# A copy of transposed probabilities goes from VectorE to ScalarE, and two weight pieces go behind the mixed copies

## The chip, the cores and the metric

The kernel runs on all 8 NeuronCores of one Trainium2 chip, each on its own half of one of four batches, with no traffic between the cores. The time is that of the slowest core, in microseconds (us) on the device.

## The reference, cut to what matters

One layer with two branches that share a normalised input:

```python
xn = layernorm(x)                                     # x: [4, 4096, 1024], no affine part
x  = x + attn(xn) + ffn(xn)

# attn: 16 heads of 64; each query sees the 128 positions up to itself
local  = softmax(q k^T / 8 within the window) v
pooled = mean of xn over chunks of 64 positions       # 64 latents
remote = softmax(rq rk^T / 8 over earlier chunks) rv @ rout_w     # 4 heads of 64
gate   = sigmoid(local @ gl_w + remote_h @ gr_w)
attn   = (gate * local + (1 - gate) * remote_h) @ out_w

# ffn: weights rounded to -1, 0, 1 times their mean absolute value,
# activations rounded to 8 bits by row
ffn = down(silu(gate(xn)) * up(xn))                   # 1024 -> 4096 -> 1024
```

A ternary weight needs the mean absolute value of its whole matrix before any element can be rounded. So each core reads the three matrices (96 half slabs of 128 x 1024) once for their absolute sums; the down matrix is rounded from a second reading inside the attention stage, gate and up in the stage after it.

## The kernel before

Each core has 2048 rows, in 16 tiles of 128. The program has three stages with a barrier of all engines between them: normalisation and transposes (0 to about 165 us), attention (to about 622), feed-forward. Each engine runs a list of instructions written out by hand; engines meet by counting semaphores. The change lies in the attention stage: `act_attn` (ScalarE) and `dve_attn` (VectorE), opposite `pe_attn` (TensorE) and `sp_attn` (the DMA queue).

The attention stage has 17 rounds, t = 0 to 16; a round does the attention of tile t, prepares K and V of tile t + 2 and Q of tile t + 1, and finishes the gate and the output projection of tile t - 1. The local scores of a tile come in two halves, and each half in two head groups, so a round has head groups g = 0 to 3. Of a group:

- `row_max(t, g)`, VectorE, takes the maximum of the scores from PSUM; `exps(t, g)`, ScalarE, four exponentials into P.
- `p_turn(t, g)`, TensorE, transposes P into PSUM bank 4 (eight 128 x 128 blocks); `pt_copy(t, g)`, VectorE, copies that bank into PT (128 x 1024, bf16); `values(t, g)`, TensorE, multiplies PT with the values into bank 5; `values_copy(t, g)`, ScalarE, takes bank 5 out into AVs.

Order on TensorE in round t: scores of half 0, latent scores; first K chunk (bank 7); wait for the latent scores to be read (`lsub`); second K chunk (bank 6); `p_turn(0)`; first Q chunk; `p_turn(1)` (which waits for `pt_copy(0)`); `values(0)`; scores of half 1; the sum of local and remote parts of tile t - 1 transposed into banks 6 and 7 ("the transposed sum"); `values(1)`; latent transposes; second Q chunk; output projection; `p_turn(2)`; first V chunk (bank 7, line 642); remote half 0; `p_turn(3)`; `values(2)`; remote half 1 (line 707), which waits for `v_copy` of bank 7; second V chunk (bank 6), which waits for the copy of remote half 0, `r_copy(0)`; `values(3)`; latent query chunk.

Order on VectorE: gate of tile t - 1 in small steps around `row_max(0)` (line 1091 is the first that waits for ScalarE's exponential of the gate, line 1249); maximum and subtraction of the latent scores (line 1112 gives `lsub`); `row_max(1)`; K copy; clips 2 and 3 of round t - 1; product with the gate; `pt_copy(0)`; K copy, Q copy; `pt_copy(1)`; latent row sum and normalisation; `row_max(2)`, `row_max(3)`; Q copy; output copies; `pt_copy(2)`; clip 0 (`wd_clips(t, 0, 1)`, line 1053); V copy (line 925); `r_copy(0)` (line 1043); `pt_copy(3)`; `r_copy(1)`; clip 1; V copy; latent query copy.

Beside all this ScalarE works through eight weight pieces of 512 KB a round, `piece(t, 0)` to `piece(t, 7)`, in four buffers. By the table SPLIT a round has either eight absolute sums (line 1210), or four of them and four pieces of the down matrix that ScalarE rounds (line 1215) and VectorE then clips to -1, 0, 1:

```python
SPLIT = [(8, 0)] * 6 + [(4, 4)] * 7 + [(8, 0), (4, 4), (8, 0)]
```

SP issues the transfers in order (line 626). The transfer of piece p waits until the buffer of piece p - 4 is free: when it was an absolute sum, after ScalarE's sum, otherwise after VectorE's clip. Between rounds SP also issues one tile of x for the output copies; the queue of GpSimd issues the write of the attention result (`attn_scr`), once a round after the output copies.

Of the kernel before, what the change touches and what calls it, by code (L numbers as in the profile page):

```python
# [10 lines left out]
BF16 = mybir.dt.bfloat16  # L11
# [29 lines left out]
def build_nc():  # L41
# [46 lines left out]
    def NEXT(name, shape, dt):  # L88
        off = cursor[0]
        cursor[0] = (off + nbytes(shape, dt) + 31) // 32 * 32  # L90
        return AT(name, shape, dt, off)
# [48 lines left out]
    PT = NEXT("PT", [128, 2, 8, 128], BF16)  # L140
# [66 lines left out]
    pb = [psum[:, 512 * i:512 * i + 512] for i in range(8)]  # L207
# [4 lines left out]
    def sem(name):  # L212
        return es.enter_context(nc.semaphore(name))
# [343 lines left out]
    t_mm = sem("t_mm")  # L557
    pt_evac = sem("pt_evac")
    a_mm = sem("a_mm")
# [23 lines left out]
    def s_view(p):  # L583

        return psum[:, 1024 * p:1024 * p + 1024].rearrange(
            "p (b h j) -> p h b j", b=2, h=4)
# [14 lines left out]
    def slab_ints(buf):  # L601

        return buf.bitcast(I16).rearrange(
            "p (n two) -> p n two", two=2)[:, :, 0]
# [297 lines left out]
    def dve_attn(e):  # L902
# [56 lines left out]
        def row_max(t, g):  # L959
            e.wait_ge(s_mm, 2 * t + g // 2 + 1)  # L960
            e.tensor_reduce(out=smax[:, g % 2, :], in_=s_view(g % 2),  # L961
                            axis=AX.XY, op=Alu.max,
                            negate=True).then_inc(mx_done, 1)

        def pt_copy(t, g):
            e.wait_ge(t_mm, 4 * t + g + 1)
            if 4 * t + g >= 2:
                e.wait_ge(a_mm, 4 * t + g - 1)
            e.tensor_copy(PT[:, g % 2, :, :].rearrange("p a n -> p (a n)"),
                          pb[4].bitcast(BF16)).then_inc(pt_evac, 1)  # L970
# [89 lines left out]
        for t in range(NT + 1):  # L1060
# [71 lines left out]
                k_copy(pb[6], 1, t + 2)  # L1132
                q_copy(pb[7], 0, t + 1)
            if now:
                pt_copy(t, 1)

                e.wait_ge(lexp, t + 1)
                e.reduce_sum(lr[:, :], lsf[:, :, :],
                             axis=AX.X).then_inc(lstep, 1)
                e.wait_ge(lstep, 2 * t + 1)  # L1140
                e.reciprocal(out=lm[:, :], in_=lr[:, :]).then_inc(lstep, 1)
                e.wait_ge(lstep, 2 * t + 2)
                if t == 0:
                    e.tensor_scalar(out=lm[:, :], in0=lm[:, :],
                                    scalar1=bins[:, 1:2], scalar2=None,
                                    op0=Alu.mult).then_inc(gstep, 1)
                    gs += 1
                    e.wait_ge(gstep, gs)
                else:
                    e.wait_ge(lt_mm, t)  # L1150
                e.tensor_tensor(
                    out=lpb[:, :].rearrange("p (h l) -> p h l", h=4),
                    in0=lsf[:, :, :], in1=lm[:, :].unsqueeze(2).broadcast_to(
                        [128, 4, 64]), op=Alu.mult).then_inc(lnorm, 1)
                row_max(t, 2)
                row_max(t, 3)
                e.wait_ge(lt_mm, t + 1)
                if prev:
                    e.wait_ge(rq_mm, t + 2)
                e.tensor_copy(lpT[:, :, :].rearrange("p a n -> p (a n)"),  # L1160
                              pb[4].bitcast(BF16)[:, 0:256]
                              ).then_inc(lt_evac, 1)
# [40 lines left out]
    def act_attn(e):  # L1203
        def piece(t, k):
            p = 8 * t + k
            buf = slabA[:, p % 4, :]
            e.wait_ge(ab_in[p % 4], 16 * (p // 4 + 1))
            if k < SPLIT[t][0]:
                idx = ABS0[t] + k
                e.activation(out=buf, in_=buf, func=AFT.Abs,  # L1210
                             accum_out=absS[:, idx:idx + 1]
                             ).then_inc(abs_done, 1)
            else:
                e.wait_ge(wd_scale, 1)
                e.activation(out=slab_ints(buf), in_=buf, func=AFT.Copy,
                             scale=wsc[:, 0:1]).then_inc(wd_round, 1)

        def exps(t, g):
            n = 4 * t + g
            e.wait_ge(mx_done, n + 1)  # L1220
            if n >= 2:
                e.wait_ge(t_mm, n - 1)
            for i in range(4):
                inst = e.activation(  # L1224
                    out=P[:, g % 2, i, :].rearrange("p (b j) -> p b j", b=2),
                    in_=s_view(g % 2)[:, i, :, :], func=AFT.Exp,
                    bias=smax[:, g % 2, i:i + 1], scale=1.0)
            inst.then_inc(ex_done, 1)

        def values_copy(t, g):  # L1230
            e.wait_ge(a_mm, 4 * t + g + 1)
            if g == 0 and t >= 1:
                e.wait_ge(m1_done, t)
            h0 = 8 * (g // 2) + g % 2
            e.copy(AVs[:, h0:h0 + 7:2, :],
                   pb[5][:, 0:264].rearrange("p (i c) -> p i c", i=4)
                   ).then_inc(a_evac, 1)

        e.wait_ge(rvo_mm, 1)
        for b in range(4):  # L1240
            inst = e.copy(RVO[:, b // 2, 512 * (b % 2):512 * (b % 2) + 512],
                          pb[b][:, :])
        inst.then_inc(rvo_ready, 1)
        for t in range(NT + 1):
            now = t < NT
            prev = t >= 1
            if prev:
                e.wait_ge(z_gate, t)
                e.activation(out=et[:, :], in_=zt[:, :], func=AFT.Exp,
                             scale=-1.0).then_inc(e_gate, 1)  # L1250
            if now:
                exps(t, 0)
                e.wait_ge(lsub, t + 1)
                e.activation(out=lsf[:, :, :], in_=lsf[:, :, :],
                             func=AFT.Exp).then_inc(lexp, 1)
                exps(t, 1)
                piece(t, 0)
                piece(t, 1)
                values_copy(t, 0)
            if prev:  # L1260
                for half in range(2):
                    e.wait_ge(mt_mm, 2 * t - 1 + half)
                    if half == 0 and t >= 2:
                        e.wait_ge(o_mm, 2 * (t - 1))
                    e.copy(mixT[:, 4 * half:4 * half + 4, :].rearrange(  # L1265
                        "p a n -> p (a n)"),
                        pb[6 + half][:, :]).then_inc(mt_evac, 1)
            if now:
                values_copy(t, 1)
                exps(t, 2)  # L1270
                exps(t, 3)
                piece(t, 2)
                piece(t, 3)
                piece(t, 4)
                values_copy(t, 2)
                piece(t, 5)
                values_copy(t, 3)
                piece(t, 6)
                piece(t, 7)
# [296 lines left out]
    def vector_program(e):  # L1576
        dve_ln(e)
        stage_end(e, dve_done)
        stage_start(e, 1)
        dve_attn(e)  # L1580
        stage_end(e, dve_done)
        stage_start(e, 2)
        dve_ffn(e)

    def scalar_program(e):
        act_ln(e)
        stage_end(e, act_done)
        stage_start(e, 1)
        act_attn(e)
        stage_end(e, act_done)  # L1590
        stage_start(e, 2)
        act_ffn(e)
# [142 lines left out]
```

## Time and profile before

| | before |
|---|---|
| median of 3 runs | 1411.29 us |
| lowest and highest | 1407.11, 1494.58 us |
| profiled execution, its own time | 1409.8 us |
| its span on the slowest core, core 2 | 1408.3 us |
| spans of the other cores | 1387.4 to 1406.9 us |
| mean granted TensorE clock by core | 0.927 to 0.938 |

The profile is of one execution. Its span runs from the first to the last instruction of core 2; the execution's own time has 1.5 us more around it. The rows below are all of core 2. PE is TensorE's matmuls, DVE is VectorE, ACT is ScalarE, SPq is the DMA queue of SyncE.

### The profile page before, as it was taken

To read this page: it belongs to the slowest core of one execution; us is meant where nothing else is said; L and a number is where in the kernel's file an instruction comes from. 1 tells how busy PE (TensorE), PEld (TensorE's weight loads), DVE (VectorE), ACT (ScalarE), POOL (GpSimd) and SP (SyncE) were. 2 spreads that over 40 slices of the span, in tenths; PEclk is the share of its full clock that TensorE was granted. 3 is DMA by queue.
4 is the path that set the end of the run, shared out by engine and by line. 5 is a ranking of instruction groups with operands and counts; after the bars stand their busy time and mean duration, and the time that the engine had idled before them with its cause. 6 is when DMAs were issued, how large, how long until landed. Compare 5 with 4: busy or idle time off the path is not lost.

```text
span 1408.3 us, 24968 instructions; the slowest of 8 cores (1387.4 to 1408.3 us)
## 1 busy us (share of the span) xinstructions
PE 1171.6 (83%) x9088; PEld 653.3 (46%) x9088; DVE 720.3 (51%) x1316; ACT 613.9 (44%) x961; POOL 150.1 (11%) x150
## 2 busy tenths in 40 slices
PE   0523588999999999824886999999999999999987
PEld 0212266776767667511333444444444444444443
DVE  4567566777878877624565333334333343333321
ACT  1647426776777776717785422122221122221300
POOL 1284000100101001000000000000000000000010
PEclk9755699999999999856799999999999999999999
DMA  9995514757566666539893011011110111100010
GB/s 211 218 227 176 169 55 156 255 182 238 199 191 214 211 211 223 175 106 317 252 297 125 1 38 38 1 38 38 38 38 5 34 38 38 38 31 1 31 60 30
DMA packets 54728, 174.14 MB, mean 124 GB/s; under 512 B 6352, under 2 KB 8656, under 8 KB 54608
## 3 DMA queue, kind: packets, MB, share of 16 engines
q1 hardware_dynamic: 43488, 145.28, 32.4%
q0 software_dynamic: 11120, 27.27, 8.0%
q8 instruction: 75, 1.23, 0.4%
q14 instruction: 45, 0.37, 0.1%
HBM read 162.03 MB, written 20.97 MB: 130 GB/s over the span
## 4 chain that ended last, share of the span: by engine, by line
PE 68%; DMA 9%; DVE 9%; ACT 6%; issue 6%; SPq 1%; DVEq 0%; ACTq 0%; POOLq 0%; POOL 0%; PEldq 0%; PEld 0%
PE psum L1516 14%; PE psum L1518 14%; PE psum L1529 8%; PE psum L1531 8%; PE psum L634 5%; DMA xb<-x_own 5%; PE psum L642 4%; PE psum L846 4%; ACT slab L1367 3%; DMA slab<-wu_l 2%; PE psum L689 2%; PE psum L1504 2%; PE psum L678 1%; PE psum L699 1%; DMA xb<-x_other 1%
## 5 line engine op out<-in xcount | busy, mean ns | idle before, releaser
L1516 PE MATMUL psum<-WG,XQ 128*128 128x512 fp8e4 x1024 | 396.4, 387 | 54.6 <-DVE WU L1411 53.1
L1518 PE MATMUL psum<-WU,XQ 128*128 128x512 fp8e4 x1024 | 396.2, 387 | 0.0
L1377 ACT ACTIVATE sg_sb<-psum,gsc 128x512 f32<-128x512 f32 x128 | 87.3, 683 | 450.0 <-PE psum L1516 450.0
L1529 PE MATMUL psum<-WD,xh 128*128 128x512 fp8e4 x512 | 197.3, 385 | 6.4 <-DVE yb L1464 6.4
L1531 PE MATMUL psum<-WD,xh 128*128 128x512 fp8e4 x512 | 197.4, 386 | 0.0
L1434 DVE SCALAR_TENSOR_TENSOR H<-psum,usc,sg_sb 128x512 f32<-128x512 f32 x128 | 95.9, 749 | 191.4 <-ACT sg_sb L1377 191.4
L1516 PEld LDWEIGHTS psum<-WG,XQ 128*128 128x128 bf16 x1024 | 101.6, 99 | 180.4 <-issue 67.3
L1518 PEld LDWEIGHTS psum<-WU,XQ 128*128 128x128 bf16 x1024 | 101.6, 99 | 121.5 <-issue 8.4
L634 PE MATMUL psum<-XN,Wqkv 128*128 128x128 bf16 x2112 | 133.4, 224 | 25.8 <-DVE lsf L1112 23.0
L1423 DVE TENSOR_SCALAR xh<-psum 128x1024 bf16<-128x1024 f16 x64 | 41.5, 687 | 218.7 <-PE psum L1504 218.6
L634 PEld LDWEIGHTS psum<-XN,Wqkv 128*128 128x128 bf16 x2112 | 124.8, 100 | 31.3 <-issue 31.0
L1224 ACT ACTIVATE P<-psum,smax 128x256 bf16<-128x256 f32 x256 | 98.9, 495 | 26.6 <-DVE smax L961 25.9
L1210 ACT ACTIVATE slabA<-slabA 128x1024 f32<-128x1024 f32 x96 | 102.1, 1093 | 6.5 <-DMA slabA<-wd_l 3.4
L1367 ACT ACTIVATE slab<-slab,wsc 128x1024 int16<-128x1024 f32 x64 | 85.5, 1421 | 26.6 <-DMA slab<-wg_l 24.9
L1439 DVE TENSOR_REDUCE hmax<-H 128x1 f32<-128x512 f32 x128 | 87.8, 686 | 13.6 <-DVE H L1434 0.5
L1529 PEld LDWEIGHTS psum<-WD,xh 128*128 128x128 bf16 x512 | 50.7, 99 | 68.9 <-issue 10.2
L1531 PEld LDWEIGHTS psum<-WD,xh 128*128 128x128 bf16 x512 | 50.7, 99 | 62.0 <-issue 3.3
L961 DVE TENSOR_REDUCE smax<-psum 128x4 f32<-128x1024 f32 x64 | 76.6, 1218 | 2.6 <-PE psum L678 1.1
L1564 POOL DMA_DIRECT2D y<-yb x16 | 9.2, 572 | 596.8 <-DVE yb L1464 596.8
L1385 ACT ACTIVATE H<-H,sh_t 128x1024 f32<-128x1024 f32 x64 | 67.9, 1136 | 5.5 <-DVE sh_t L1455 5.5
L642 PE MATMUL psum<-Wqkv,XN 128*128 128x512 bf16 x272 | 63.9, 379 | 0.0
L846 PE MATMUL psum<-Wout,mixT 128*128 128x512 bf16 x256 | 60.6, 393 | 1.3 <-ACT mixT L1265 1.3
(161 smaller groups left out, 1408.8 us busy)
## 6 DMA issues: line engine op xcount, KB each, us to landing
slabA<-wd_l SPq DMA_DIRECT2D x64, 512.0 KB, 6.2
slabA<-wg_l SPq DMA_DIRECT2D x32, 512.0 KB, 6.2
slabA<-wu_l SPq DMA_DIRECT2D x32, 512.0 KB, 6.6
slab<-wg_l SPq DMA_DIRECT2D x32, 512.0 KB, 6.9
slab<-wu_l SPq DMA_DIRECT2D x32, 512.0 KB, 6.5
xb<-x_own SPq DMA_DIRECT2D x16, 512.0 KB, 22.5
xb<-x_other SPq DMA_DIRECT2D x16, 512.0 KB, 7.9
xres<-x_own SPq DMA_DIRECT2D x16, 512.0 KB, 8.0
```

The costliest lines, as they stand in the source:

```text
L634: inst = e.matmul(bank[:, 128 * oc:128 * oc + 128], Wqkv[:, kk, c0:c0 + 128], XN[:, j, kk, :], start=(kk == 0), stop=(kk == 7))
L642: inst = e.matmul(bank[:, :], XN[:, j, kk, :], Wqkv[:, kk, c0:c0 + 512], start=(kk == 0), stop=(kk == 7))
L846: inst = e.matmul(pb[7 - half][:, :], mixT[:, kk, :], Wout[:, kk, 512 * half:512 * half + 512], start=(kk == 0), stop=(kk == 7))
L1210: e.activation(out=buf, in_=buf, func=AFT.Abs, accum_out=absS[:, idx:idx + 1]).then_inc(abs_done, 1)
L1224: inst = e.activation(out=P[:, g % 2, i, :].rearrange("p (b j) -> p b j", b=2), in_=s_view(g % 2)[:, i, :, :], func=AFT.Exp, bias=smax[:, ...
L1367: e.activation(out=slab_ints(buf), in_=buf, func=AFT.Copy, scale=wsc[:, 1 + (idx % 8) // 4: 2 + (idx % 8) // 4]).then_inc(slab_round, 1)
L1434: e.scalar_tensor_tensor(out=hp, in0=pb[2 + i % 2][:, :], scalar=usc[:, t:t + 1], in1=sg_sb[:, i % 2, :], op0=Alu.mult, op1=Alu.mult).then ...
L1439: e.reduce_max(hmax[:, 8 * t + nt:8 * t + nt + 1], hp, axis=AX.X, apply_absolute_value=True).then_inc(hmax_ready, 1)
L1516: gi = e.matmul(bg[:, :], XQ[:, t % 4, kk, :], WG[:, nt, kk, :], start=(kk == 0), stop=(kk == 7))
L1518: ui = e.matmul(bu[:, :], XQ[:, t % 4, kk, :], WU[:, nt, kk, :], start=(kk == 0), stop=(kk == 7))
L1529: e.matmul(pd[:, 0:512], xh[:, k % 2, kc, :], WD[:, kc, 0:512], start=(kc == 0), stop=(kc == 31))
L1531: inst = e.matmul(pd[:, 512:1024], xh[:, k % 2, kc, :], WD[:, kc, 512:1024], start=(kc == 0), stop=(kc == 31))
```

## The change

VectorE no longer makes the copy of head group 1; ScalarE makes it, behind the exponentials of groups 0 and 1 and before the values copy of group 0, with the same waits and the same signal. Pieces 0 and 1 of the round, which stood in that place on ScalarE, go behind the two copies of the transposed sum (mixT, line 1265) and before `values_copy(t, 1)`. Every other order stays.

```diff
@@ dve_attn
             if now:
-                pt_copy(t, 1)
 
                 e.wait_ge(lexp, t + 1)
                 e.reduce_sum(lr[:, :], lsf[:, :, :],
@@ act_attn
+        def pt_copy_act(t):
+
+            e.wait_ge(t_mm, 4 * t + 2)
+            if t >= 1:
+                e.wait_ge(a_mm, 4 * t)
+            e.copy(PT[:, 1, :, :].rearrange("p a n -> p (a n)"),
+                   pb[4].bitcast(BF16)).then_inc(pt_evac, 1)
+
@@
                 exps(t, 1)
-                piece(t, 0)
-                piece(t, 1)
+                pt_copy_act(t)
                 values_copy(t, 0)
             if prev:
                 for half in range(2):
@@
                         pb[6 + half][:, :]).then_inc(mt_evac, 1)
             if now:
+                piece(t, 0)
+                piece(t, 1)
                 values_copy(t, 1)
                 exps(t, 2)
                 exps(t, 3)
```

## Rows read from the trace of the kernel before

**Rows 1.** Windows: us, busy (count) of PE, PEld, DVE, ACT, POOL, clock, DMA, GB/s

```profile
225.00:245.00 20.00, 16.98 (x200) 13.14 (x201) 12.98 (x24) 14.27 (x34) 2.53 (x2) 0.91 0.51 160
...
274.23:298.96 24.73, 23.56 (x321) 17.25 (x318) 18.26 (x35) 17.49 (x41) 2.49 (x2) 1.00 0.62 206
373.58:399.01 25.43, 23.77 (x322) 17.30 (x320) 20.65 (x39) 18.47 (x37) 2.49 (x2) 1.00 0.66 204
```

**Rows 2.** Timeline of TensorE, 382 to 397: start, us, instruction, idle before

```profile
383.04 0.61 PE L689 MATMUL psum<-identb,P 128*128 128x128 bf16 x8 [0.48 <-DVE PT L969]
...
391.97 0.61 PE L689 MATMUL psum<-identb,P 128*128 128x128 bf16 x8
...
395.30 0.59 PE L707 MATMUL psum<-RVO,lpT 128*128 128x512 bf16 x2
395.90 1.46 PE L642 MATMUL psum<-Wqkv,XN 128*128 128x512 bf16 x6
```

**Rows 3.** Timeline of ScalarE, 380 to 393

```profile
380.95 1.08 ACT L1210 ACTIVATE slabA<-slabA 128x1024 f32<-128x1024 f32 x1
...
384.32 0.38 ACT L1235 COPY AVs<-psum 128x264 f32<-128x264 f32 x1 [1.17 <-PE psum L699]
386.00 1.07 ACT L1265 CAST mixT<-psum 128x512 bf16<-128x512 f32 x2 [1.31 <-PE psum L822]
...
390.09 1.14 ACT L1210 ACTIVATE slabA<-slabA 128x1024 f32<-128x1024 f32 x1
...
392.17 1.51 ACT L1215 ACTIVATE slabA<-slabA,wsc 128x1024 int16<-128x1024 f32 x1
```

**Rows 4.** Timeline of VectorE, 374 to 400

```profile
384.00 0.68 DVE L969 COPY PT<-psum 128x1024 bf16<-128x1024 bf16 x1
...
393.79 0.78 DVE L1053 TENSOR_SCALAR WD<-slabA 128x1024 fp8e4<-128x1024 int16 x1 [0.25 <-ACT slabA L1215]
394.48 0.67 DVE L925 TENSOR_TENSOR vext<-psum,vb 128x512 bf16<-128x512 f32 x1
395.08 0.67 DVE L1043 TENSOR_TENSOR rem<-psum,routb 128x512 f32<-128x512 f32 x1
```

**Rows 5.** Groups of ScalarE, 0 to 170: count, busy, mean ns, idle before

```profile
L395 ACT COPY XN<-psum 128x1024 bf16<-128x1024 bf16 x17 | 15.9, 1014 | 1.2 <-PE psum L455 1.2
```

**Rows 6.** Timeline of all engines, 292.4 to 302, around piece 7 of round 3

```profile
292.43 0.33 SPq L626 DMA_DIRECT2D slabA<-wd_l  x1
...
299.73 1.06 ACT L1210 ACTIVATE slabA<-slabA 128x1024 f32<-128x1024 f32 x1 [0.24 <-DMA slabA<-wd_l]
...
300.79 0.20 ACT L1249 ACTIVATE et<-zt 128x16 f32<-128x16 f32 x1
...
301.79 0.17 DVE L1091 TENSOR_SCALAR et<-et 128x16 f32<-128x16 f32 x1
```

**Rows 7.** Line 626, transfers issued at 292.4, 317.2 and 282.8

```profile
DMA to landing us min/median/max: 7.2/7.2/7.2
...
DMA to landing us min/median/max: 6.0/6.0/6.0
...
DMA to landing us min/median/max: 3.6/3.6/3.6
```

**Rows 8.** Timeline of ScalarE, 323 to 325.5, piece 7 of round 4

```profile
324.12 1.04 ACT L1210 ACTIVATE slabA<-slabA 128x1024 f32<-128x1024 f32 x1
```

**Rows 9.** The chain that ended last, 590 to 612

```profile
597.38 6.76 DMA slabA<-wu_l
```

**Rows 10.** Timeline of TensorE, 226 to 234 and 276 to 284

```profile
227.99 2.39 PE L634 MATMUL psum<-XN,Wqkv 128*128 128x128 bf16 x32 [3.32 <-DVE lsf L1112]
...
233.64 0.56 PE L689 MATMUL psum<-identb,P 128*128 128x128 bf16 x7
...
279.02 1.95 PE L634 MATMUL psum<-XN,Wqkv 128*128 128x128 bf16 x32 [1.09 <-DVE lsf L1112]
...
283.04 0.61 PE L689 MATMUL psum<-identb,P 128*128 128x128 bf16 x8
```

## The prediction, made before the change was run

> **What bounds the kernel now.** The change lies in the attention stage alone, so I read that stage round by round. The table of busy time over windows [rows 1] holds one round of each kind, from one round's first score matmul to the next one's (t = 3 and t = 7). In both TensorE is busy for some 23.6 of 25 us; VectorE and ScalarE have 5 to 7 us of idle time each, at full granted clock. A round of the first kind (all eight weight pieces are absolute sums) takes 24.73 us; rounds 1 to 5, 13 and 15 are of this kind after round 0. A round of the second kind (four sums, then four pieces that are rounded and clipped) takes 25.43 us; there are eight, t = 6 to 12 and 14. Since TensorE runs nearly without a gap, an edit pays or costs only by what it does to a wait of TensorE, and the question is how much slack stands between the moved ScalarE work and TensorE.
>
> ScalarE's rows of t = 7 [rows 3] show that slack. It idles 1.17 us before the first values copy and 1.31 us before the mixed copies. From 386.00, where the mixed copies begin, to piece 4, which begins at 392.17, there is no idle time: mixed copies, values copy, eight exponentials, pieces 2, 3, 4. VectorE's rows [rows 4] show who is behind piece 4: the clip of it begins at 393.79 after 0.25 us of waiting for ScalarE, then come the V copy at 394.48 and the remote copy at 395.08. TensorE's second remote matmul waits for that V copy (395.30), and its next V chunk waits for that remote copy, which ends at 395.75, and begins at 395.90 [rows 2]. So ScalarE's piece 4 is within about 0.05 us of being TensorE's bound in each of the eight rounds.
>
> **The change part by part.** (1) VectorE loses one copy of a full bank, 0.68 us [rows 4]. Behind it stand the latent row sum, the normalisation and two row maxima, all up to 0.7 us earlier. None of them is what TensorE is late for there: values of head group 1 and the latent transposes come after the mixed transposes, and their inputs are there. Gain: zero.
>
> (2) ScalarE gains the same copy. The nearest row is ScalarE's own copy of the same shape from PSUM in the first stage, 1.01 us [rows 5]. The transposes that it waits for begin at 383.04 and take 0.61 [rows 2], so it runs from about 383.7 to 384.75, where the old one ran 384.00 to 384.68. The values copy behind it begins at some 384.7 instead of 384.32 and ends at 385.1, still before the mixed copies' input at 386.00 [rows 3]. TensorE wants both only behind its mixed transposes, whose first half is what ScalarE waits for at 386.00. The copy fits into the two idle stretches that lose their filling when the pieces leave. Cost: zero; if the copy took over 2.2 us it would begin to delay TensorE. What is queued behind its new wait on ScalarE is that values copy and the mixed copies, nothing else before 386.
>
> (3) Pieces 0 and 1 leave 380.95, where they filled ScalarE's wait for TensorE, and go behind the mixed copies. Pieces without a wait follow each other by 1.04 us (390.09 to 392.17 is two), so everything from the values copy of group 1 to piece 4 comes 2.08 us later. Exponentials 2 and 3 then end at about 391.0 and 392.4; TensorE turns the first of them at 391.97 [rows 2] and the second behind the V chunk that follows, so both are covered, the first by 1.0 us. Piece 4 is not covered: clip at 395.87 instead of 393.79, V copy, remote copy, V chunk all behind it. With the 0.05 to 0.1 us of slack the price is **2.0 us a round, eight rounds, 16.0 us**. The bounds are 1.9 and 2.1. Nothing later in the round gives it back: ScalarE itself catches up, but TensorE's V chunk is what sets the next round's start.
>
> (4) In the rounds of the first kind no clip waits, and the price comes through the DMA queue. SP issues the transfer of piece 6 when piece 2 has been summed and that of piece 7 when piece 3 has. In round 3 the transfer of piece 7 is issued at 292.43, takes 7.2 us, and ScalarE waits 0.24 us for it (299.73); behind it stands the gate's exponential at 300.79, and behind that VectorE's gate chain at 301.79, which also waits for its row maximum [rows 6, 7]. The exponential ends at 300.99, and with some 0.1 us for the release the gate could have gone at 301.10: slack 0.69. With the issue 2.08 later the gate is late by 2.08 - 0.69 = 1.4 us, and the latent scores, hence TensorE's second K chunk, with it. In round 4 the same transfer takes 6.0 us and lands 0.9 us before ScalarE takes it up at 324.12 [rows 7, 8]; there the price is 0.2. I take 1.0, because of the six such transfers (rounds 1 to 5 and 13) four took 6.6 to 6.9, nearer to the dear end: **6 rounds by 1.0 is 6.0 us**, bounds 1.2 and 8.4. In the second kind of round this path costs nothing more, since the round itself is 2 us longer.
>
> (5) Pieces 0 and 1 also release the transfers of pieces 4 and 5, issued some 6 us later, at about 388.2 and 389.2 in the frame of t = 7. SP's queue holds them back in order, and pieces 6 and 7 behind them. The transfer of piece 4 of round 3, issued at 282.8 with the queue empty, took 3.6 us [rows 7]; so it lands at 391.8, wanted at 394.2. No cost; at 7.2 us, the dearest row, it would land 1.2 us late.
>
> (6) Tail: round 15 ends with the chain running through the transfer of piece 7, 597.38 for 6.76 us, then the gate, and all of the last output projection behind it [rows 9]. Issued 2.08 later it costs **2.1 us** (1.0 if it lands faster, since its long flight overlaps a write that is then over). Round 0 has no mixed copies and waits for its row maximum at the new place of the pieces; zero.
>
> (7) TensorE's clock. Where TensorE had waited 3.32 us for the latent scores at 227.99, the K chunk, the transposes and the Q chunk after it took 5.65 us to the next transposes (233.64); in round 3, after 1.09 us, they took 4.02 [rows 10]. The mean granted clock from 225 to 245 is 0.91, in round 3 it is 1.00 [rows 1]. One fall to the lower of the two levels, 1.2 instead of 2.4 GHz, costs 1.6 us. The new waits are about 2.1 to 2.5 us, between those two. I take one fall: **1.6 us**; bounds none and fourteen (22 us).
>
> Sum: 16.0 + 6.0 + 2.1 + 1.6 = 25.7 us. The profiled execution took 1409.8 us by its own time, 1.5 under the median 1411.3; 1409.8 + 25.7 = 1435.5, forecast **1436 us**, 1.8% slower. Bounds of the terms without the clock: 15.2 + 1.2 + 1.0 = 17.4 (1427) and 16.8 + 8.4 + 2.1 = 27.3 (1437); two or three falls of the clock make it 1442.
>
> **Rivals.** A: faster, because VectorE is the bound. If the 0.68 us taken from VectorE reached TensorE in every round and ScalarE's slack swallowed the pieces, the stage would be 16 x 0.68 = 10.9 us shorter: 1399. It decides from the point where VectorE's queue, not ScalarE's, is late at the clip. For it: VectorE is the busier of the two (20.65 against 18.47 us of a round [rows 1]). Against it: VectorE waits 0.25 us for ScalarE at just that clip [rows 4]. The Trainium skill (Perfetto Trace Analysis, section Optimizing Scalar/DVE Operations) says that offloading from VectorE to ScalarE makes sense if VectorE is saturated; by that rule with 20.65 of 25.43 us it gains little, and the trace agrees in that VectorE has idle time. Chance 0.05.
>
> B: the delay is mostly absorbed. Some row that I call tight is not (the clips shorten, the earlier row maxima let ScalarE start its exponentials sooner), and only half of part 3 and little of part 4 arrive: 8 + 2 + 2 = 12, 1422. Against it: the exponentials follow the mixed copies without idle time, so an earlier maximum brings nothing. Chance 0.14.
>
> C: the clock falls in most rounds, 10 to 14 times 1.6 on top of 24.1: 1450 to 1456. For it: the new waits return in each round at the same place; the low stretch at 227.99 followed such a wait for latent scores. Against it: the waits in the second kind of round come in two parts, broken by a remote matmul. The Trainium skill (TensorE: Matmul & The Clock Gate, section HAM oscillation — how this bites in real kernels) tells of kernels in which every turn of a loop pays this; the run after will show whether this one does. Chance 0.13. D: the later transfers of pieces 4 and 5 land late, 1.2 us in fourteen rounds, on top: 1452. Against it: the 3.6 us row [rows 7]. Chance 0.05.
>
> **How the numbers follow.** My own case has 0.63, from 1427 to 1442. Range: 1420 to 1452; below it lie A and the low end of B, above it half of C. Two per cent (1439.5, about what a measurement of this kernel can tell from no change) cuts my own case at its upper quarter: 0.16 of it and all of C and D are slower, 0.34. Faster by over 2% would need 1383, more than A gives: 0.01. Within: 0.65.
>
> **What the profile after would show.** Rounds of the second kind at about 27.4 us, a VectorE wait of over 2 us for ScalarE ahead of the first clip, a TensorE wait of about 2 us before the second remote matmul; rounds of the first kind at 25.0 to 26.2, with a growing TensorE wait for the latent scores; a ScalarE copy of 1.0 us; the round's two first pieces after the mixed copies. Wrong would be: second kind still at 25.4 (the clip had slack), or first kind unchanged (transfers land faster), or a granted clock in the stage well below 1.

## The result, and the profile after

The changed kernel takes 1445.9 us, median of 4 runs (1441.4 to 1447.1), against 1409.2 for the kernel before: a ratio of 1.0263, 95% interval 1.0224 to 1.0301. One execution of before (1494.58 us) was in a slower state, in which the cores of one die show a lower clock, and the ratio leaves it out. The forecast was 1436 in a range of 1420 to 1452. The range held the time, near its upper end; my own case (1427 to 1442) and its 1.8% did not, and the loss is more than the two per cent to which I had given 0.34.

The profiled execution of after took 1446.9 us; its slowest core is core 4, and all rows of after are of that core. Line numbers near the edit have moved: the sums are L1209, the rounding pieces L1214, the new copy L1234, the values copy L1242, the gate's exponential L1256, the mixed copies L1271. The page's first line:

```profile
span 1445.3 us, 24968 instructions; the slowest of 8 cores (1418.5 to 1445.3 us)
```

**A round of the second kind.** ScalarE's timeline in round 7 of after, which answers to [rows 3]:

```profile
403.04 1.01 ACT L1234 COPY PT<-psum 128x1024 bf16<-128x1024 bf16 x1 [2.71 <-PE psum L689]
...
405.25 1.07 ACT L1271 CAST mixT<-psum 128x512 bf16<-128x512 f32 x2 [0.92 <-PE psum L822]
406.21 1.07 ACT L1209 ACTIVATE slabA<-slabA 128x1024 f32<-128x1024 f32 x1
...
413.50 1.51 ACT L1214 ACTIVATE slabA<-slabA,wsc 128x1024 int16<-128x1024 f32 x1
```

Piece 4 begins 8.25 us after the mixed copies, where it was 6.17: 2.08 later. The copy takes 1.01 us, and ScalarE still waits 0.92 us between the values copy behind it and the mixed copies. VectorE's and TensorE's timelines of the same round, which answer to [rows 4] and [rows 2]:

```profile
415.11 0.69 DVE L1053 TENSOR_SCALAR WD<-slabA 128x1024 fp8e4<-128x1024 int16 x1 [2.34 <-ACT slabA L1214]
415.72 0.68 DVE L925 TENSOR_TENSOR vext<-psum,vb 128x512 bf16<-128x512 f32 x1
```

```profile
416.55 0.59 PE L707 MATMUL psum<-RVO,lpT 128*128 128x512 bf16 x2 [1.88 <-DVE vext L925]
417.15 1.89 PE L642 MATMUL psum<-Wqkv,XN 128*128 128x512 bf16 x8
```

VectorE waits 2.34 us for piece 4 where it waited 0.25, and TensorE waits 1.88 us for the V copy behind it.

**A round of the first kind.** The last two pieces of round 3, all engines; they fall into the first 5 us of round 4, which starts at 305.47, and answer to [rows 6]:

```profile
306.75 1.06 ACT L1209 ACTIVATE slabA<-slabA 128x1024 f32<-128x1024 f32 x1 [1.79 <-DMA slabA<-wd_l]
...
309.23 1.06 ACT L1209 ACTIVATE slabA<-slabA 128x1024 f32<-128x1024 f32 x1 [1.34 <-DMA slabA<-wd_l]
...
310.29 0.20 ACT L1256 ACTIVATE et<-zt 128x16 f32<-128x16 f32 x1
...
310.59 0.17 DVE L1091 TENSOR_SCALAR et<-et 128x16 f32<-128x16 f32 x1 [2.21 <-ACT et L1256]
```

ScalarE waits for the transfers of pieces 6 and 7, the gate's exponential stands behind them, and VectorE waits 2.21 us for it. TensorE's second K chunk of round 4 then waits 3.40 us for the latent scores, where it waited 1.09 in before:

```profile
312.55 1.95 PE L634 MATMUL psum<-XN,Wqkv 128*128 128x128 bf16 x32 [3.40 <-DVE lsf L1112]
```

The transfer of piece 7 of round 3, line 626, answers to [rows 7]; below it that of piece 7 of round 1, issued at 242.5:

```profile
L626 SPq DMA_DIRECT2D slabA<-wd_l x1: 327/327/327, 301.0 to 301.0; - x1
...
DMA to landing us min/median/max: 8.1/8.1/8.1
...
DMA to landing us min/median/max: 9.4/9.4/9.4
```

TensorE's timeline at the start of round 3, behind the late gate of round 2, answering to [rows 10]:

```profile
283.63 3.57 PE L634 MATMUL psum<-XN,Wqkv 128*128 128x128 bf16 x32 [2.41 <-DVE lsf L1112]
```

After a wait of 2.41 us for the latent scores the K chunk takes 3.57 us where it took 1.95. The table of windows for after: round 3, round 8, rounds 2 to 6 together, rounds 7 to 12 together (columns as in [rows 1]; the granted clock is the third number from the end). Below it stands one row of the kernel before on its core 4, for its rounds 2 to 6 and the first 0.3 us of round 7:

```profile
277.53:305.47 27.94, 25.17 (x321) 18.86 (x318) 17.93 (x34) 18.42 (x41) 2.49 (x2) 0.94 0.63 197
420.26:447.69 27.43, 23.89 (x322) 17.35 (x318) 20.07 (x38) 19.18 (x38) 2.49 (x2) 1.00 0.62 192
...
246.97:392.72 145.75, 125.53 (x1583) 93.93 (x1581) 91.04 (x175) 93.02 (x204) 12.47 (x10) 0.93 0.60 188
392.72:557.74 165.02, 143.34 (x1897) 104.05 (x1894) 120.37 (x228) 115.39 (x223) 14.93 (x12) 1.00 0.60 192
```

```profile
243.93:368.46 124.53, 118.38 (x1585) 86.73 (x1583) 93.11 (x181) 88.83 (x199) 12.46 (x10) 1.00 0.70 213
```

Where the time went, core 4 of after against core 2 of before (span 1408.3), by the starts of the rounds: rounds 7 to 12 took 165.0 against 152.9 us, 12.1 for six rounds, 2.0 each; rounds 2 to 6 took 145.75 against 124.1, 21.6 more, of which 2.0 is the clip's price in round 6; round 14 took 30.2 against 24.8, 5.4 more, again with 2.0 of the clip; round 13 took 25.4 in both, as the gate that its piece 7 makes late is the one of round 14. So the clip cost 16.1 us in eight rounds, and the late gates 23.0 us in the six rounds that they reach (2 to 6 and 14). The rest of the program is 2.1 us shorter, which makes the 37.0 between the two spans.

The 23.0 us can be split by what TensorE did. Its waits for the latent scores in these six rounds grew from 6.7 to 20.5 us, 13.8 more. Its busy time in them grew from 141.6 to 150.9 us, and 9.0 of these 9.3 are matmuls that ran at the lower clock; the other 0.3 us come with the clip's wait, at full clock too. Five of the six rounds have a mean granted clock of 0.89 or 0.94; round 4, with its wait of 3.40 us, has 1.00. Core 4 is also the dearest of the eight: its six rounds took 175.9 us, those of the other cores of the same execution 162.5 to 173.0, against 148.9 in before. In single rounds from 7 to 12 the clock fell on some of the others, as in round 9 of core 2:

```profile
440.38:469.45 29.07, 25.54 (x322) 18.34 (x319) 20.06 (x38) 19.90 (x38) 2.49 (x2) 0.94 0.60 203
```

### The profile page after: what moved, and what is told of

The parts are those of the page before. It is cut to its first block, busy times and chain, and to the rows that moved or that the text cites. A ratio compares the mean times of both kernels' runs of the same rounds, so it can differ in the third digit from the quotient of the medians.

```text
span 1445.3 us, 24968 instructions; the slowest of 8 cores (1418.5 to 1445.3 us)
## 1 busy us (share of the span) xinstructions
PE 1179.1 (82%) x9088; PEld 660.7 (46%) x9088; DVE 715.9 (50%) x1300; ACT 627.3 (43%) x977; POOL 150.3 (10%) x150
## 4 chain that ended last, share of the span: by engine, by line
PE 57%; ACT 12%; DMA 12%; DVE 9%; issue 8%; SPq 1%; DVEq 0%; ACTq 0%; POOLq 0%; POOL 0%; PEldq 0%; PEld 0%
PE psum L1524 13%; PE psum L1526 13%; PE psum L1537 8%; PE psum L1539 8%; DMA xb<-x_own 4%; PE psum L634 4%; ACT P L1223 3%; ACT slabA L1209 3%; ACT slab L1375 3%; DMA slab<-wu_l 2%; PE psum L642 2%; PE psum L1512 2%; DMA slabA<-wd_l 1%; DMA slabA<-wu_l 1%; DMA slabA<-wg_l 1%
## 5 line engine op out<-in xcount | busy, mean ns | idle before, releaser
L634 PE MATMUL psum<-XN,Wqkv 128*128 128x128 bf16 x2112 | 139.7, 229 | 38.9 <-DVE lsf L1112 35.8
L634 PEld LDWEIGHTS psum<-XN,Wqkv 128*128 128x128 bf16 x2112 | 130.9, 103 | 43.9 <-issue 43.6
L1209 ACT ACTIVATE slabA<-slabA 128x1024 f32<-128x1024 f32 x96 | 102.2, 1089 | 22.1 <-DMA slabA<-wd_l 11.5
L1375 ACT ACTIVATE slab<-slab,wsc 128x1024 int16<-128x1024 f32 x64 | 85.7, 1420 | 25.6 <-DMA slab<-wg_l 23.7
L1537 PEld LDWEIGHTS psum<-WD,xh 128*128 128x128 bf16 x512 | 50.7, 99 | 68.8 <-issue 10.1
## 6 DMA issues: line engine op xcount, KB each, us to landing
xb<-x_own SPq DMA_DIRECT2D x16, 512.0 KB, 23.7
```

The lines of the kernel that those rows point to most:

```text
L634: inst = e.matmul(bank[:, 128 * oc:128 * oc + 128], Wqkv[:, kk, c0:c0 + 128], XN[:, j, kk, :], start=(kk == 0), stop=(kk == 7))
L1209: e.activation(out=buf, in_=buf, func=AFT.Abs, accum_out=absS[:, idx:idx + 1]).then_inc(abs_done, 1)
L1375: e.activation(out=slab_ints(buf), in_=buf, func=AFT.Copy, scale=wsc[:, 1 + (idx % 8) // 4: 2 + (idx % 8) // 4]).then_inc(slab_round, 1)
L1537: e.matmul(pd[:, 0:512], xh[:, k % 2, kc, :], WD[:, kc, 0:512], start=(kc == 0), stop=(kc == 31))
```

## The experiments

Times are medians, ratios are to the kernel before on the same chip. Rows of an experiment are of its slowest core.

**e1 and e2: each half of the change alone.** e1 has the copy on ScalarE, and pieces 0 and 1 in their old place ahead of it; e2 has the old copy and the moved pieces.

```diff
 # e1, against after                      # e2, against before
+                piece(t, 0)             -                piece(t, 0)
+                piece(t, 1)             -                piece(t, 1)
                 pt_copy_act(t)                           values_copy(t, 0)
                 values_copy(t, 0)        ... mixed copies ...
 ... mixed copies ...                    +                piece(t, 0)
-                piece(t, 0)             +                piece(t, 1)
-                piece(t, 1)                              values_copy(t, 1)
```

Expected of e1: 

> The copy of head group 1 is made by ScalarE, but pieces 0 and 1 keep their old place, ahead of it. Theory (the moved pieces cost everything, the copy nothing): the copy ends about 0.9 us before the mixed copies need ScalarE, rounds of 24.7 and 25.4 us, the time of before, 1409 us, within 3. Rival (the copy itself, 1.0 us on ScalarE for 0.68 on VectorE, delays the values copy and the mixed copies): each round longer by 0.3 us or more, 1414 to 1420. Rival (VectorE was the bound): up to 10 us faster.

Expected of e2: 

> The copy stays on VectorE; pieces 0 and 1 alone go behind the mixed copies. Theory: the whole loss of the change, 1443 to 1449, with rounds of the second kind at 27.4. Rival (copy and move cost together): 1420 to 1435.

Measured: e1 1408.6 us, ratio 1.000 (0.9987 to 1.0012). e2 1443.9 us, ratio 1.0245 (1.0212 to 1.0277), whose interval overlaps that of after. ScalarE's timeline in e1, round 7:

```profile
379.97 1.07 ACT L1209 ACTIVATE slabA<-slabA 128x1024 f32<-128x1024 f32 x1
...
381.77 1.01 ACT L1234 COPY PT<-psum 128x1024 bf16<-128x1024 bf16 x1 [0.64 <-PE psum L689]
382.68 0.39 ACT L1242 COPY AVs<-psum 128x264 f32<-128x264 f32 x1
383.98 1.07 ACT L1273 CAST mixT<-psum 128x512 bf16<-128x512 f32 x2 [0.92 <-PE psum L822]
```

The copy fits between two waits for TensorE, 0.64 us before it and 0.92 after the values copy, even with the pieces in place. It costs nothing and brings nothing that can be measured (0.1% either way); the move of the two pieces is the whole loss.

**e3 and e4: the move in one kind of round.** The new place holds only where the condition does; elsewhere the pieces stand ahead of the copy.

```diff
 # e3, first kind; e4 has SPLIT[t][1] > 0 in this place and == 0 in the other
+                if SPLIT[t][1] > 0:
+                    piece(t, 0)
+                    piece(t, 1)
                 pt_copy_act(t)
 ...
-                piece(t, 0)
-                piece(t, 1)
+                if SPLIT[t][1] == 0:
+                    piece(t, 0)
+                    piece(t, 1)
```

Expected of e3: 

> As after, but pieces 0 and 1 have the new place only in the rounds with eight sums (t = 0 to 5, 13, 15) and the old one in the eight others. Theory: the second kind of round is back at 25.4, so the time is that of after less 8 by 2.0, some 1430 (1425 to 1433); the rest of the loss, 16 to 24 us, is the late transfer of piece 7, the late gate and falls of the clock. Rival (the clip path is the whole loss): 1410 to 1414.

Expected of e4: 

> As after, but the new place only in the eight rounds with four sums and four rounded pieces (t = 6 to 12 and 14). Theory: 8 by 2.0 on top of before, 1425 (1423 to 1428), rounds of the first kind at 24.7. Rival (loss spreads by the clock into all rounds): 1435 or more.

Measured: e3 1421.6 us, ratio 1.0107 (1.0075 to 1.0139); e4 1427.8 us, ratio 1.0142 (1.0113 to 1.0171). Windows of e3: round 4, of the first kind, and round 8, of the second:

```profile
300.76:330.98 30.22, 26.17 (x322) 19.88 (x319) 17.94 (x34) 18.40 (x41) 2.49 (x2) 0.89 0.58 177
412.42:437.84 25.42, 23.76 (x321) 17.31 (x318) 20.14 (x38) 19.33 (x38) 2.49 (x2) 1.00 0.63 203
```

Both kinds lose by themselves. In e3 rounds 7 to 12 are back at 25.4 to 25.8, and single rounds of the first kind take up to 30.2 us at a granted clock of 0.89. Rounds 6 and 14, of the second kind but with a gate that a round of the first kind has made late, take 27.6 and 28.5. e3 is 3 us under its expected interval: the two parts, 1.1 and 1.4%, make 2.5 together against 2.6 of after. e4 kept to the theory's interval.

**e5, e6, e7: cut each link.** If piece 7's transfer costs by holding the gate, and piece 4 by holding the V copy, an order in which nothing urgent stands behind either should bring the time back without moving the two pieces.

```diff
 # e5, against after, ScalarE            # e6, against after, VectorE
             if now:                                   pt_copy(t, 2)
                 exps(t, 0)              -                wd_clips(t, 0, 1)
+            if prev:                    ...
+                piece(t - 1, 7)                          r_copy(1, t)
+            if now:                     -                wd_clips(t, 1, 2)
 ...                                     +                wd_clips(t, 0, 2)
                 piece(t, 6)
-                piece(t, 7)             # e7: both
```

Expected of e5: 

> As after, but piece 7 of a round goes behind the first exponentials of the next, so neither the gate nor those exponentials wait for its transfer. Theory (in rounds of the first kind the loss is the gate held up by the transfer of piece 7): those rounds are back near 24.8 us, those of the second kind stay at 27.4, and the last gate comes some 3 us earlier: 1421, within 1418 to 1427. Rival (late transfers hurt elsewhere, for instance at pieces 4 to 6): 1435 or more.

Expected of e6: 

> As after, but VectorE makes clip 0 behind the second remote copy, together with clip 1, so the V copy and the remote copy don't wait for ScalarE's piece 4. Theory: the wait ahead of the V copy is gone, but the late piece 7 then holds the gate in this kind of round too, which the 2 us had hidden: rounds of the second kind between 25.4 and 27.5, 1430 to 1442. Rival (the clip alone was the price there): 25.4 in all eight, 1425 to 1430. Rival (VectorE's clip was not on the path): 1445.

Expected of e7: 

> As after, with both edits: clip 0 late and piece 7 behind the next first exponentials. Theory (these two links carry the whole loss): back at the time of before or slightly under it, 1403 to 1413. Rival (something else of the move costs too): 1418 or more.

Measured: e5 1428.9 us, ratio 1.0156 (1.0132 to 1.018); e6 1436.9, ratio 1.0209 (1.0174 to 1.0245); e7 1408.1, ratio 0.9996 (0.9976 to 1.0016). Windows of e5, round 3 and round 9; of e6, rounds 9 and 10; of e7, rounds 3 and 8:

```profile
275.67:300.68 25.01, 23.55 (x321) 17.26 (x318) 17.76 (x34) 17.93 (x41) 2.49 (x2) 1.00 0.67 211
434.19:461.61 27.42, 23.88 (x321) 17.33 (x318) 20.07 (x38) 19.31 (x38) 2.49 (x2) 1.00 0.61 194
```

```profile
433.43:461.35 27.92, 25.02 (x322) 18.60 (x319) 20.22 (x38) 19.41 (x38) 2.49 (x2) 0.94 0.57 191
461.35:487.34 25.99, 23.71 (x321) 17.27 (x318) 20.09 (x38) 18.86 (x37) 2.48 (x2) 1.00 0.60 206
```

```profile
272.02:297.03 25.01, 23.45 (x319) 17.24 (x318) 17.76 (x34) 18.36 (x41) 2.49 (x2) 1.00 0.68 210
397.10:422.48 25.38, 23.61 (x320) 17.27 (x319) 20.00 (x38) 18.71 (x37) 2.49 (x2) 1.00 0.64 209
```

e5 brings the first kind back to 25.0 and leaves the second at 27.4; it is 2 us over its interval. Three of its second-kind rounds took 28.4 to 29.5 at a granted clock of 0.94, and a fourth 28.1 at full clock. In e6 the clip no longer holds TensorE, and the late gate takes its place: in 14 of its rounds VectorE waits for the gate's exponential, up to 2.1 us, and these rounds take 25.0 to 29.3. With both, the loss is gone although pieces 0 and 1 stand where the change put them. By the ratios e5 alone saves 1.1% against after and e6 alone 0.5%, both together 2.7%, more than the sum: each link hides a part of the other. What e6 saves is within the noise, as its interval overlaps that of after. In e7 the transfer of piece 7 of round 3 still takes 8.1 us; nothing urgent stands behind it. Line 626 there:

```profile
DMA to landing us min/median/max: 8.1/8.1/8.1
```

**e9 and e11: does the late gate reach TensorE by the latent scores?** Against after, on VectorE, the maximum and subtraction of the latent scores and `row_max(1)` stand ahead of the gate's steps; e11 also moves clips 2 and 3.

```diff
                 row_max(t, 0)
+            latent maximum, subtraction (lsub); row_max(t, 1)      # e9, e11
             gate steps (line 1091 and on)
-            latent maximum, subtraction (lsub); row_max(t, 1)
             k_copy(pb[7], 0, t + 2)
+            pt_copy(t, 0)                                          # e11
-            wd_clips(t - 1, 2, 4)                                  # e11
             gate product (m1)
+            wd_clips(t - 1, 2, 4)                                  # e11
-            pt_copy(t, 0)                                          # e11
```

Expected of e9: 

> As after, but on VectorE the maximum and subtraction of the latent scores and the second row maximum stand ahead of the gate's steps, so a late gate doesn't hold back the latent scores that TensorE waits for. Theory (the late gate reaches TensorE by the latent scores): 1.0 to 1.7 us less in each of the six rounds with a late gate, and fewer falls of the clock: 1432, within 1425 to 1440. Rival (it reaches TensorE as much by the first exponentials, which stand behind piece 7 on ScalarE): 1441 to 1446.

Expected of e11: 

> As e9 (after, with the latent scores ahead of the gate's steps), but clips 2 and 3 stand behind the gate product, and the copy of head group 0 ahead of it. In e9 the first of these clips began while GpSimd's product of the gate and the remote part ran, and took 2.07 us instead of 0.68, and rounds of the second kind took 30.5 us. Theory (that clip was held until GpSimd's product ended): every clip at 0.68 to 0.70 again, TensorE's 2.4 us wait for the copy of head group 0 gone, rounds of the second kind at 26.5 to 27.5, 1424 to 1432. Rival (the rounds of e9 are long for another reason, the order of latent scores and gate): 1441 or more.

Measured: e9 1450.5 us, ratio 1.029 (1.027 to 1.031), outside both intervals; e11 1417.2, ratio 1.0052 (1.0025 to 1.008), 7 us better than expected. Windows of e9, rounds 3 and 9:

```profile
276.31:302.34 26.03, 23.87 (x321) 17.28 (x318) 19.15 (x34) 17.55 (x41) 2.49 (x2) 1.00 0.68 207
443.54:473.99 30.45, 25.69 (x321) 18.25 (x318) 21.46 (x38) 19.58 (x38) 2.49 (x2) 0.94 0.51 166
```

In the first kind the theory held for most of the loss: 25.5 to 26.1 us on this core, all at full clock, where after has up to 30.6. In part the rival held too: TensorE now waits there up to 1.1 us for the first exponentials, which stand behind piece 7, and up to 1.15 for the copy of head group 0. In the second kind something new costs 3 us. The timeline of all engines in round 9 of e9 shows it:

```profile
449.44 1.89 POOL L1300 TENSOR_TENSOR m<-rem,gb 128x1024 bf16<-128x1024 f32 x1 [14.97 <-DVE gb L1111]
449.82 2.07 DVE L1053 TENSOR_SCALAR WD<-slabA 128x1024 fp8e4<-128x1024 int16 x1
```

The gate's steps now come right ahead of clip 2, so GpSimd's product begins 0.4 us before that clip, and the clip ends 0.56 us after GpSimd does. The copy of head group 0 stands behind the clip, and TensorE waits 2.4 us for it; the clock falls too (0.94). In e11 no clip meets it, all 32 take 0.68 to 0.70, and rounds of the second kind take 26.7. Line 1053 in e11:

```profile
L1053 DVE TENSOR_SCALAR WD<-slabA x32: 678/684/695, 367.9 to 594.7; 128x1024 fp8e4<-128x1024 int16 x32
```

**e8 and e10: a version that beats both.** e8 is e1 with piece 7 late as in e5 and VectorE's order of e11. e10 adds the late clip of e6.

Expected of e8: 

> A version meant to beat both: before, with the copy of head group 1 on ScalarE behind the pieces, piece 7 behind the next first exponentials, the maximum and subtraction of the latent scores and the second row maximum ahead of the gate's steps on VectorE, the copy of head group 0 ahead of the gate product, and clips 2 and 3 behind that product. Theory: TensorE's wait for the latent scores (1.1 us a round) and for the first copy (0.5 us in the second kind) go, and 3 us at the end: 1385 to 1395. Rival (ScalarE's or the transfers' own cycle of about 24 us becomes the bound): 1398 to 1405.

Expected of e10: 

> The new order of e8, with clip 0 behind the second remote copy. Theory (in e8 clip 0 again holds the V copy, TensorE waits 0.45 us for it): rounds of the second kind from 25.5 to 24.6 us, 1392, within 1388 to 1396. Rival (ScalarE's queue, in which the rounding pieces are 0.4 us longer each, is the bound there): unchanged, 1398 to 1401.

Measured: e8 1399.8 us, ratio 0.9937 (0.9918 to 0.9956), by the rival's size; e10 1395.7, ratio 0.9903 (0.9884 to 0.9922), in the theory's interval. Windows of e10, rounds 3 and 8:

```profile
269.29:293.51 24.22, 23.71 (x321) 17.26 (x318) 18.25 (x34) 18.14 (x42) 2.49 (x2) 1.00 0.71 211
391.72:416.71 24.99, 23.93 (x321) 17.36 (x318) 20.47 (x38) 19.33 (x38) 2.49 (x2) 1.00 0.62 196
```

e10 is 13 us under the kernel before. In e8 clip 0 again held the V copy by 0.4 us; with it late the second kind goes from 25.5 to 25.0, not to the 24.6 expected. TensorE is busy for 23.7 of 24.2 us in the first kind, so little is left there.

## Why the prediction came out as it did

- **Part 1 and 2, the copy: zero.** Shown by e1, ratio 1.000. The copy took 1.01 us as in [rows 5] and began 10.3 us after the start of its round, where 10.1 was worked out. Rival A (VectorE is the bound, 1399) falls with it.
- **Part 3, the clip's path: 2.0 us in each of eight rounds, 16.0.** Measured 2.0 in each of rounds 7 to 12, 16.1 in all; VectorE's wait grew from 0.25 to 2.34 us as forecast. e4 puts it in place alone; it is 20.0 us slower than before, 4 more than 16.0. On its slowest core, where TensorE's new wait is 2.1 us, three of the eight rounds have a granted clock of 0.94 or 0.95.
- **Part 4, the late transfer of piece 7: the mechanism held, its size failed.** This term was mis-sized: 6 rounds by 1.0, bounds 1.2 and 8.4; measured 13.8 us of new waits for the latent scores. The lateness of the issue was right. The transfer has to be seen against the start of the next round, in which the gate needs it. In round 3 it was issued 6.5 us ahead of that start (292.43 against 298.96, [rows 6]) and now 4.5 (301.0 against 305.47), so 2.1 us later, and it is 2.1 us in each of the six rounds on all eight cores. What failed is that I kept the flight as it was: these six transfers took 6.0 to 7.2 us in before and 7.2 to 9.4 in after. For round 3 that closes the sum: 2.1 of issue and 0.9 of flight (8.1 against 7.2) less the slack of 0.7 make 2.3, and TensorE's wait in round 4 grew from 1.09 to 3.40, by 2.3. My 1.4 by the same sum lacks the 0.9. Six times 1.4 is the upper bound of 8.4; the 5.4 beyond it are the longer flights. Below that bound I had taken 6.0.
- **The lateness does not add up from round to round.** It looks as if it did: seen from the start of round 3, the gate's exponential comes 32.8 us after it (277.53) instead of 26.6 (274.23), 6.2 later, of which 2.9 come from the late K chunk of that same round (1.3) and its lower clock (1.6). But they put off the start of round 4 as well: round 3 took 27.9 us instead of 24.7, so against round 4 the exponential is 3.0 us later, the 2.1 and the 0.9. In rounds 7 to 12 the round itself is 2.0 us longer, so the transfer is issued 6.5 us ahead of the next start as before, and this path costs nothing there, as written.
- **Part 5, pieces 4 and 5: no cost.** e7 has the same order and no loss, which bears it out; rival D falls.
- **Part 6, the tail: 2.1.** Measured 0.4: from the start of round 15 to the end of the program it is 832.1 us against 831.6. The last piece 7 was issued only 1.0 us later in its round (21.7 against 20.7 us) and its transfer took 5.0 us instead of 6.8, so the gate's exponential came 0.9 us earlier. My lower end was 1.0.
- **Part 7, the clock: 1.6.** Measured 9.0 us of longer matmuls in the six rounds with a late gate. This term was mis-sized too, in the number of falls and not in the price of one: rounds 3, 6 and 14 have some 1.6 us more of busy time each, round 2 has 2.0, round 5 has 2.3, and round 4 none. On core 4 rounds 7 to 12 stayed at 1.00. Parts 3, 4 and 7 together measured 38.9 us where the forecast had 23.6; the falls and the longer flights are what took the time over 1442. Rival C was right that the falls are more than one, and wrong in having 10 to 14 of them.
- **Rival B (absorbed):** nothing in rounds 7 to 12 gave anything back.
- **The chances.** My own case (0.63) and the half of C inside the range (0.065) make 0.70 already, so the 0.65 for the range was below its own parts.

What stays open: why the transfer of piece 7 takes longer when it is issued later. In round 3 of before it is issued at 292.43, ahead of the write of the attention result (293.47), and in after at 301.0, behind that write (299.98), but no run separated the two. The split of the 23.0 us into 13.8 of waits and 9.0 of clock is read from one core's trace; no run changed the clock alone. In e5, e9 and e11 the waits shrink in the first kind of round, and the clock is back at 1.00 there.

## What to carry to other kernels

Work that fills an engine's wait is free only where it stands. Before moving it, list what is queued without idle time between the new place and the next consumer, and count the DMAs that its instructions release. Where the late end of a transfer holds the start of the next round's chain, measure its issue against that round's start and not against its own: a delay that puts off both does not count. Then don't take its flight from a row at the old time of issue, and count the falls of the clock that the new waits can bring, on the dearest core if that one sets the time. And where two links of equal lateness stand side by side, cutting one shows the other; only both give the time back.

## What the runs showed of the hardware

A VectorE clip from SBUF to SBUF (128 x 1024, int16 to fp8) takes 0.68 us, and took 2.07 when GpSimd's product from SBUF had begun 0.4 us before it (e9); it ended 0.56 us after GpSimd's. In e11 the same happened to VectorE's product with the gate, which has two inputs in SBUF and otherwise takes 1.22 us:

```profile
432.92 1.89 POOL L1300 TENSOR_TENSOR m<-rem,gb 128x1024 bf16<-128x1024 f32 x1 [12.47 <-DVE gb L1111]
...
434.11 1.79 DVE L1125 TENSOR_TENSOR m<-AVs,ga 128x1024 bf16<-128x1024 f32 x1
```

It ended 1.09 us after GpSimd's. Both ended later than GpSimd by nearly their whole own length (0.56 of 0.68, 1.09 of 1.22), so they were held until it was done, and not slowed. The copies from PSUM on VectorE beside the same product kept their 0.68 or 0.69. The Trainium skill (SBUF — State Buffer, section SBUF: two separate sides) says that GpSimd and VectorE, when VectorE's instruction uses two ports or has two inputs in SBUF, share a pair of ports that one of them holds for a whole instruction while the other is blocked; the trace agrees.

The length of one wait of TensorE did not tell by itself whether the clock fell. On core 4 of after the K chunk after a wait of 2.41 us took 3.57 instead of 1.95 us (round 3, granted clock 0.94), while after a wait of 3.40 us it took 1.95 (round 4, 1.00), and the waits of 1.88 us in rounds 7 to 12 were not followed by a fall either (1.00). On core 2 of the same execution the V chunk behind such a wait of 1.87 us took 2.81 us instead of 1.89 (round 9, 0.94). The Trainium skill (TensorE: Matmul & The Clock Gate, section HAM oscillation — how this bites in real kernels) tells of a kernel that pays this in every turn of its loop; here it was some rounds, and others on each core.
